# Attention scores: one fp32 matmul of 32 rows per head, in place of block-diagonal keys in three passes

## What was changed

The columns of wq and wk are regrouped on the host, so that the 128 rows of query group g hold head g of each of the four old groups, 32 rows each. Keys and queries stay fp32 and aren't split; the zero blocks and low parts go away. The eight heads of a half of a tile are eight fp32 matmuls of 32 rows, 128 weight columns and 77 moving columns; they alternate between two row tiles of the array, and each row tile writes its own PSUM bank. The first half of the scores of tile 0 moves behind all the queries and two transposes of x, and the order on ScalarE and VectorE at the start is changed with it.

```diff
--- before.py
+++ after.py
@@ -83,8 +83,7 @@
         wp_lo = sb("wp_lo", [P, DC, D], F32R)
         wfc_t = sb("wfc_t", [P, DC, F], BF16)
         wpj_t = sb("wpj_t", [P, FC, D], BF16)
-        keys_hi = sb("keys_hi", [P, G, GK], F32R)
-        keys_lo = sb("keys_lo", [P, G, GK], F32R)
+        keys = sb("keys", [P, G, KEYS], F32)
         pairs = sb("pairs", [P, G * NPT * (GV + P)], F32)
 
         vals = pairs[:, 0:G * NPT * GV].rearrange("p (g c n) -> p g c n", g=G, c=NPT)
@@ -100,8 +99,7 @@
         xn = sb("xn", [P, QT, D], F32)
         xn_hi = sb("xn_hi", [P, DC, QT * P], F32R)
         xn_lo = sb("xn_lo", [P, DC, QT * P], F32R)
-        q_hi = sb("q_hi", [P, 2, G, QT * P], F32R)
-        q_lo_first = sb("q_lo_first", [P, G, QT, P], F32R)
+        q = sb("q", [P, 2, G, QT * P], F32)
         prob = sb("prob", [P, 2, SC], F32)
         o_rows = sb("o_rows", [P, D], F32)
         o_hi = sb("o_hi", [P, G, P], F32R)
@@ -143,8 +141,6 @@
         b_raw, b_rest = b_stage[:, 0, :], b_stage[:, 1, :]
         b_terms = b_stage[:, 2:4, :].rearrange("p k n -> p (k n)").bitcast(BF16)[:, 0:3 * P].rearrange("p (k n) -> p k n", n=P)
 
-        q_lo = [q_lo_first[:], wq_lo[:].rearrange("p t (g n) -> p g t n", n=P)]
-
         hq_t = prob[:].rearrange("p a b -> p (a b)")[:, 0:F].bitcast(BF16).rearrange("p (s c n) -> p s c n", s=2, c=FC)
         xn2 = xn[:, 0:2, :]
 
...
@@ -368,8 +364,6 @@
 
             rstd1(0)
             rstd1(1)
-            nc.gpsimd.memset(keys_hi[:].bitcast(F32), 0.0).then_inc(zeroed, 1)
-            nc.gpsimd.memset(keys_lo[:].bitcast(F32), 0.0).then_inc(zeroed, 1)
             nc.gpsimd.memset(v_rows[:], 1.0).then_inc(zeroed, 1)
             nc.gpsimd.memset(vals, 0.0).then_inc(zeroed, 1)
             nc.gpsimd.memset(b_rows[:], 0.0).then_inc(zeroed, 1)
@@ -431,7 +425,7 @@
 
             def evacuate_q(half, g, b):
                 act.wait_ge(q_done, half * G + g + 1)
-                nc.scalar.copy(q_hi[:, half, g, :], bank[b]).then_inc(q_hi_ready, 1)
+                nc.scalar.copy(q[:, half, g, :], bank[b]).then_inc(q_ready, 1)
 
             def exponentials(t, first, groups):
 
@@ -501,25 +495,23 @@
                 evacuate_xn(t)
             upper_wq(0)
             act.wait_ge(k_done, 1)
-            act.wait_ge(zeroed, 4)
-            for h in range(HG):
-                rows = slice(h * HD, (h + 1) * HD)
-                nc.scalar.mul(keys_hi[rows, :, h * KEYS:(h + 1) * KEYS],
-                              bank[K_BANK][rows, 0:GK].rearrange("p (g k) -> p g k", g=G),
-                              float(HD) ** -0.5).then_inc(keys_hi_ready, 1)
+            nc.scalar.mul(keys[:], bank[K_BANK][:, 0:GK].rearrange("p (g k) -> p g k", g=G),
+                          float(HD) ** -0.5).then_inc(keys_ready, 1)
             upper_wq(1)
             evacuate_q(0, 0, 0)
             evacuate_q(0, 1, 1)
-            act.wait_ge(zeroed, 6)
+            act.wait_ge(zeroed, 4)
             act.wait_ge(v_done, 1)
             nc.scalar.copy(v_rows[0:KEYS, :, 0:HD], bank[V_BANK][0:KEYS, :].rearrange("k (h d) -> k h d", h=HEADS)
                            ).then_inc(v_rows_ready, 1)
+            evacuate_q(0, 2, 2)
+            evacuate_q(0, 3, 3)
+            evacuate_xn(QT)
+            evacuate_xn(QT + 1)
             exponentials(0, 0, 1)
-            evacuate_q(0, 2, 2)
+            evacuate_xn(QT + 2)
             exponentials(0, 1, 1)
-            evacuate_q(0, 3, 3)
-            for t in range(QT, TILES):
-                evacuate_xn(t)
+            evacuate_xn(QT + 3)
             act.wait_ge(wp_loaded, 16)
             nc.scalar.copy(wp_hi[:], wp_raw).then_inc(wp_hi_ready, 1)
             for t in range(TILES):
@@ -609,13 +601,6 @@
                 nc.vector.tensor_tensor(wq_lo[:, :, part], wq_raw[:, :, part], wq_hi[:, :, part].bitcast(F32),
                                         ALU.subtract).then_inc(wq_lo_ready, 1)
 
-            def lower_q(half, g, b):
-
-                dve.wait_ge(q_hi_ready, half * G + g + 1)
-                nc.vector.tensor_tensor(q_lo[half][:, g], bank[b].rearrange("p (t n) -> p t n", n=P),
-                                        q_hi[:, half, g, :].bitcast(F32).rearrange("p (t n) -> p t n", n=P),
-                                        ALU.subtract).then_inc(q_lo_ready, 1)
-
             def bias_added(t, hf):
 
                 cols = slice(hf * HH * KEYS, (hf + 1) * HH * KEYS)
@@ -742,26 +727,14 @@
                 moments1(pair)
             lower_wq(1)
 
-            dve.wait_ge(zeroed, 5)
-            for h in range(HG):
-                rows, cols = slice(h * HD, (h + 1) * HD), slice(h * KEYS, (h + 1) * KEYS)
-                dve.wait_ge(keys_hi_ready, h + 1)
-                nc.vector.scalar_tensor_tensor(keys_lo[rows, :, cols],
-                                               bank[K_BANK][rows, 0:GK].rearrange("p (g k) -> p g k", g=G),
-                                               float(HD) ** -0.5, keys_hi[rows, :, cols].bitcast(F32),
-                                               ALU.mult, ALU.subtract).then_inc(keys_lo_ready, 1)
-            lower_q(0, 0, 0)
-            lower_q(0, 1, 1)
             for t in range(QT, TILES):
                 normalize1(t)
+            for hf in range(2):
+                weight_maxima(0, hf)
+            scale_weights(0)
+            lower_xn(QT)
             bias_added(0, 0)
             maxima(0, 0)
-            for hf in range(2):
-                weight_maxima(0, hf)
-            lower_q(0, 2, 2)
-            scale_weights(0)
-            lower_q(0, 3, 3)
-            lower_xn(QT)
             lower_xn(QT + 1)
             bias_added(0, 1)
             lower_xn(QT + 2)
@@ -804,8 +777,6 @@
                     if early:
                         weight_maxima(late, 0)
                     weight_maxima(late, 1)
-                for g in Q_AT.get(t, ()):
-                    lower_q(1, g, g % 2)
                 if late:
                     scale_weights(late)
                 if t == TILES - 1:
@@ -883,17 +854,17 @@
 
             def scores(t, hf):
                 half, i = t // QT, t % QT
-                rows = slice(i * P, (i + 1) * P)
+                tokens = slice(i * P, (i + 1) * P)
                 at_least(pe, biased, 2 * (t - 1) + hf + 1)
                 if hf == 1:
                     at_least(pe, wchunk_out, 2 * chunks_before(t - 1))
-
-                pe.wait_ge(q_lo_ready, 2 * G if half else 2 * hf + 2 if t == 0 else G if t < 3 else G + 2)
-                for g in (2 * hf, 2 * hf + 1):
-                    dst = bank[g][:, 0:GK]
-                    nc.tensor.matmul(dst, q_hi[:, half, g, rows], keys_hi[:, g, :], start=True, stop=False)
-                    nc.tensor.matmul(dst, q_hi[:, half, g, rows], keys_lo[:, g, :], start=False, stop=False)
-                    last = nc.tensor.matmul(dst, q_lo[half][:, g, i], keys_hi[:, g, :], start=False, stop=True)
+                pe.wait_ge(keys_ready, 1)
+                pe.wait_ge(q_ready, 2 * G if half else G if t < 3 else G + 2)
+                for g in range(G):
+                    for b in (2 * hf, 2 * hf + 1):
+                        rows = slice(b * HD, (b + 1) * HD)
+                        last = nc.tensor.matmul(bank[b][:, g * KEYS:(g + 1) * KEYS], q[rows, half, g, tokens],
+                                                keys[rows, g, :], start=True, stop=True, tile_position=(b * HD, 0))
                 last.then_inc(s_done, 1)
 
             def transpose_probs(t, g):
@@ -1014,14 +985,13 @@
                 last = nc.tensor.matmul(bank[V_BANK][0:KEYS, :], ctx_sb[:, c, :], wv_raw[:, c, :],
                                         start=c == 0, stop=c == DC - 1)
             last.then_inc(v_done, 1)
-            pe.wait_ge(keys_lo_ready, HG)
-            scores(0, 0)
             pe.wait_ge(wq_hi_ready, 2)
             for g in range(G // 2, G):
                 queries(0, g, g)
-            pe.wait_ge(keys_lo_ready, HG)
+            pe.wait_ge(keys_ready, 1)
             transpose_xn(QT)
             transpose_xn(QT + 1)
+            scores(0, 0)
             pe.wait_ge(v_rows_ready, 1)
             transpose_xn(QT + 2)
             transpose_xn(QT + 3)
@@ -1129,7 +1099,9 @@
     batches, length, dim = x.shape
     parts = CORES // batches
     rows = length // parts
-    whole = {"wq": np.asarray(L0_xattn_wq_w).T, "wk": np.asarray(L0_xattn_wk_w).T,
+    grouped = [np.asarray(w).T.reshape(dim, HEADS // 4, 4, -1).transpose(0, 2, 1, 3).reshape(dim, dim)
+               for w in (L0_xattn_wq_w, L0_xattn_wk_w)]
+    whole = {"wq": grouped[0], "wk": grouped[1],
              "wv": np.asarray(L0_xattn_wv_w).T, "wp": np.asarray(L0_xattn_proj_w).T,
              "proj_b": L0_xattn_proj_b, "w_fc": L0_ffn_w_fc, "b_fc": L0_ffn_b_fc,
              "w_proj": L0_ffn_w_proj, "b_proj": L0_ffn_b_proj}
```

(8 more changed lines are left out.)

## What the kernel has to compute

```python
qp = (layernorm(x) @ wq.T).reshape(B, N, 16, 32) * 32 ** -0.5      # N = 2048, 512 columns
kp = (ctx @ wk.T).reshape(B, 77, 16, 32)
vp = (ctx @ wv.T).reshape(B, 77, 16, 32)
attn = softmax(einsum('bnhd,bmhd->bhnm', qp, kp) + attn_bias)
x = x + einsum('bhnm,bmhd->bnhd', attn, vp).reshape(B, N, 512) @ wp.T + proj_b
x = x + lowprec_linear(gelu(lowprec_linear(layernorm(x), w_fc, b_fc)), w_proj, b_proj)
```

## The kernel as it stood

| what | value |
|---|---|
| time, median of 3 runs | 218.47 us (218.0 to 218.65) |
| the profiled execution's own time | 217.89 us |
| its span on the slowest core | 215.3 us (cores: 211.2 to 215.3) |
| busy: TensorE, VectorE, ScalarE, GpSimd | 93%, 74%, 58%, 71% of the span |
| chain that ended last | PE 82%, DVE 5%, issue 4%, DMA 3%, ACT 2%, POOL 2% |

### Its profile

How to read it: one execution, slowest core, us unless ns; L and a number is a source line. 1 busy time by engine, 2 the same in 40 slices (tenths; PEclk the granted TensorE clock), 3 DMA queues, 4 the chain that set the end, 5 groups by cost and what they waited for, 6 DMA issues and landing times.

```text
span 215.3 us, 4468 instructions; the slowest of 8 cores (211.2 to 215.3 us)
## 1 busy us (share of the span) xinstructions
PE 200.5 (93%) x1320; PEld 149.6 (69%) x1320; DVE 159.1 (74%) x248; ACT 124.9 (58%) x274; POOL 152.3 (71%) x135
## 2 busy tenths in 40 slices
PE   5559999979899999999999999999999999999884
PEld 5459858978888988989999858765454545545441
DVE  2599287798734949789797866979998987754841
ACT  0061515789728637778897978638445746346430
POOL 2398400797907588979888908496999999979550
PEclk9955699999999999999999999999999999999999
DMA  5999997138035081853500000000010101101021
GB/s 131 267 289 320 323 291 223 24 122 290 25 89 223 2 312 24 292 193 122 195 3 2 5 0 0 3 0 0 5 50 0 50 3 49 49 3 49 0 84 63
DMA packets 10781, 22.47 MB, mean 104 GB/s; under 512 B 2525, under 2 KB 3591, under 8 KB 10247
## 3 DMA queue, kind: packets, MB, share of 16 engines
q1 hardware_dynamic: 10759, 22.20, 32.3%
HBM read 19.91 MB, written 2.12 MB: 102 GB/s over the span
## 4 chain that ended last, share of the span: by engine, by line
PE 82%; DVE 5%; issue 4%; DMA 3%; ACT 2%; POOL 2%; SPq 1%; DVEq 0%; ACTq 0%; POOLq 0%
PE psum L971 13%; PE psum L990 10%; PE psum L919 10%; PE psum L909 5%; PE psum L874 4%; PE psum L877 4%; PE psum L881 3%; PE psum L969 3%; PE psum L1006 3%; PE psum L980 3%; PE psum L941 3%; PE psum L935 3%; PE psum L936 3%; DMA x_all<-x 3%; PE psum L950 2%
## 5 line engine op out<-in xcount | busy, mean ns | idle before, releaser
L327 POOL TENSOR_TENSOR hid<-hid,hmag 128x2048 f32<-128x2048 f32 x8 | 29.2, 3650 | 28.8 <-DVE hmag L674 28.8
L442 ACT ACTIVATE prob<-prob,nmx 128x77 f32<-128x77 f32 x128 | 34.7, 357 | 2.1 <-DVE nmx L634 2.1
L971 PE MATMUL psum<-wfc_t,xn 128*128 128x512 bf16 x128 | 32.8, 379 | 0.0
L492 ACT COPY prob<-psum 128x1024 bf16<-128x1024 bf16 x16 | 16.1, 1014 | 24.4 <-PE psum L980 24.4
L330 POOL TENSOR_TENSOR hq<-hid,hmag 128x2048 bf16<-128x2048 f32 x8 | 29.2, 3649 | 1.5 <-POOL hid L327 0.5
L990 PE MATMUL psum<-wpj_t,prob 128*128 128x512 bf16 x128 | 29.3, 379 | 0.0
L410 POOL TENSOR_TENSOR hq<-hid,hmag 128x512 bf16<-128x512 f32 x24 | 27.0, 1152 | 2.2 <-DVE hid L727 2.2
L919 PE MATMUL psum<-pairs 103*128 103x132 f32 x192 | 25.1, 279 | 1.1 <-DVE xn_lo L602 0.7
L919 PEld LDWEIGHTS psum<-pairs 103*128 103x128 f32 x192 | 23.0, 190 | 2.3 <-issue 1.9
L971 PEld LDWEIGHTS psum<-wfc_t,xn 128*128 128x128 bf16 x128 | 12.5, 98 | 13.8
L990 PEld LDWEIGHTS psum<-wpj_t,prob 128*128 128x128 bf16 x128 | 12.2, 98 | 14.0 <-issue 1.3
(11 more groups left out here) (112 smaller groups left out, 447.8 us busy)
## 6 DMA issues: line engine op xcount, KB each, us to landing
bias_in<-bias SPq DMA_DIRECT2D x8, 616.0 KB, 7.6
hid<-w_fc SPq DMA_DIRECT2D x4, 1024.0 KB, 11.1
hid<-w_proj SPq DMA_DIRECT2D x4, 1024.0 KB, 6.0
x_all<-x SPq DMA_DIRECT2D x8, 256.0 KB, 7.9
out<-x_all SPq DMA_DIRECT2D x8, 256.0 KB, 2.0
wfc_t<-wk SPq DMA_DIRECT2D x1, 1024.0 KB, 8.1
wpj_t<-wq SPq DMA_DIRECT2D x2, 512.0 KB, 10.3
wfc_t<-wv SPq DMA_DIRECT2D x1, 1024.0 KB, 13.5
```

The lines of the kernel that those rows point to most:

```text
L327: nc.gpsimd.tensor_tensor(w, w, magic, ALU.add).then_inc(wchunk_sum, 1)
L442: last = nc.scalar.activation(part, part, ACT.Exp, bias=nmx[:, t % 2, h:h + 1])
L492: nc.scalar.copy(hq_t[:, t % 2, hf * (FC // 2):(hf + 1) * (FC // 2), :].rearrange("p a b -> p (a b)"), bank[T4_BANK + hf].bitcast(BF16)).t ...
L971: last = nc.tensor.matmul(bank[k], xq_t[:, t % 2, c, :], wfc_t[:, c, k * D:(k + 1) * D], start=False, stop=c == DC - 1)
```

## Forecast, written ahead of the run

TensorE was taken to set the pace where the change acts, with fp32 weight loads binding the scores. 218.5 + 1.5 (changes between tiled and full-array work) + 1 (later first softmax) = 221 us, 80% range 213.5 to 232.5.

## Measured

Run time went up by 3.0%.

The kernel after takes 224.68 us (224.0 to 225.05) beside 218.55 us for the kernel before: ratio 1.0298, 95% interval 1.027 to 1.0327, so slower by 3%, about 6.1 us. Ratios and intervals are of the fast executions alone, so they aren't quite the quotients of the medians (one of the six executions of the kernel before took 246.09 us in a slower state). The span of the profiled execution goes from 215.3 to 222.5 us.

A forecast was written before the change was run, and what follows sets the result against it.

The forecast's parts named there:

- TensorE sets the pace of the steady part: From 97 to 107 us TensorE is busy for the whole 10.00 us, so score time added or removed moves the end.
- Sixteen pairs of weight load and matmul per half of a tile's scores, bound by fp32 weight loads of 128 columns, the two row tiles side by side: Scores: 16 pairs per half, about 0.105 us each at full clock; side by side 0.84 us, no gain, no loss.
- 0.05 to 0.1 us per half for changing to tiled work and back, 1.5 us in all: Scores: nearly full overlap, with 0.05 to 0.1 us lost per half changing between tiled and full-array work, about +1.5 us.
- 1 us at the start for a first softmax that begins later: Start: scores(0,0) moves behind all queries, delaying the first softmax; TensorE busy 7.42 of 9 us there, estimated +1 us.
- Removed VectorE work gains little: VectorE: the low parts of queries and keys go away, little of that on the path; no size given.
- The way to 214 us: Scores: tiles overlap and 32-row loads don't bind, a half takes 0.52 us, total about 214 us; chance of faster 0.36.
- the 232 us of loads one after another: Scores: 16 pairs one after another take 1.68 us per half, +13 us over 16 halves; range top 232.5 us.

## Afterwards

### Why the prediction was right in its direction and wrong in its size

The prediction was 221 us, 2.5 us slower; the kernel became 6.1 us slower. The main cause of the measured outcome is the order at the start: with the regrouped weights every score needs all four query groups, so the first softmax, which had been hidden under the queries of the last two groups, begins behind them. With this order alone, block-diagonal keys kept, the kernel took 222.54 us, some 4 of the 6.1 us. The remaining 2 or so come from the changes between row tiles and full array in the steady part (the tiles of attention behind the first), which is 2.75 us longer in the trace.

- **TensorE sets the pace of the steady part: right.** One tile of it went from 10.18 to 10.77 us at full clock, with TensorE busy in all of it in both kernels.
- **Sixteen pairs of weight load and matmul per half of a tile's scores, bound by fp32 weight loads of 128 columns, the two row tiles side by side: right.** The starts in the trace come in pairs 6 to 7 ns apart, one pair every 0.112 us: 8 x 0.112 = 0.89 us beside the 0.84 forecast. With the heads of one row tile behind one another a half took 1.55 us in place of 1.05 and the kernel 241.91 us. The Trainium skill, "TensorE: Matmul & The Clock Gate", section "LDWEIGHTS (loading the stationary operand)", says that a load of 32 rows by 128 columns costs as much as one of 128 rows. The records agree: 187 ns here, 188 ns for the queries' 128 rows.
- **0.05 to 0.1 us per half for changing to tiled work and back, 1.5 us in all: the first term that was mis-sized.** No row of the kernel before priced it. The half itself took 1.05 us (0.20 above the three passes), and the three transposes behind it 0.50 in place of 0.33, since the next change shows there: 0.37 us per half, 12 x 0.37 = 4.4 us in the steady part. Of these 2.75 remain in the span, because other steps became shorter (the first products of most tiles 0.68 us in place of 0.80, and some waits). One added change there and back in each half cost 0.25 us without the transpose that forced it, and on a core that had no further half clock from it the span became 4.2 us longer (226.6 beside 222.4 us). The Trainium skill, "TensorEngine Tiling (Array Packing)", section "Key Properties", says that changing the tiling mode drains TensorE; the trace agrees, with 0.20 us between the starts of the last full-array transpose and the first row-tile matmul, where neighbouring transposes lie 0.11 us apart.
- **1 us at the start for a first softmax that begins later: the second and larger term that was mis-sized.** It was estimated from TensorE's idle time there (7.42 busy of 9.00 us). But the wait grew: from the last query to the first transpose of outputs it is 17.05 us in place of 11.35. Of these 5.7 us more, 1.2 come back in front of the last query, from where the first scores have moved; 4.5 are lost. About 3 us are the softmax itself: with the order of the start alone, a core that kept the full clock there still needed 15.20 us (0.85 of it the moved scores). The rest goes with the clock, which the prediction left out. TensorE, with 4.84 of 7.20 us busy from 40.0 to 47.2 us, was granted half clock from 45.8 to 52.6 us: twelve products of values took 2.98 us, beside 1.59 at full clock.
- **What the clock costs at the end is about 1 us; why the slowest core doesn't give it back stays open.** With idle transposes put into TensorE's waits for the first softmax no core fell to half clock near 45 us, and two cores that didn't fall later either took 220.9 and 221.3 us, beside 221.6 to 222.5 us on cores of the kernel after that had been at half clock as long before the softmax. The kernel took 225.19 us, no less: two other cores fell at 57 us. Moving ScalarE's copy of 1.90 us out of the start's path gained nothing that can be told (224.42 us).
- **Removed VectorE work gains little: nothing in the traces speaks against it.** In the kernel after VectorE waits 7.73 us at one stretch for the copies of x at the start. No run tests it alone.
- **The way to 214 us (32-row loads that don't bind): didn't happen**, nor did the 232 us of loads one after another. With all four row tiles in one block the steady part did come back to that of the kernel before (74.90 beside 75.20 us), and the kernel took 222.02 us: the start's loss alone.

### What to carry to other kernels

Before regrouping operands, ask what the first consumer needs: if it needed a part of a long product and now needs all of it, the work that was hidden under the rest of the product moves to the path, and an engine that looked full waits. Row tiles paid here when neighbouring instructions went to different row tiles and when the work was in few, long blocks: each way there and back cost 0.25 to 0.37 us, as much as two or three rounds of row-tile matmuls (0.112 us). And when a block between two dependent steps shrinks, look for the wait that it covered.

### What was not expected of the hardware

- Four row tiles run side by side with fp32 weight loads as well as two do: 32 records in 1.06 us, 16 in 1.05.
- The clock fell in steady parts in which TensorE was never idle, once the scores were cut by more changes or went through one row tile at a time: stretches of 3.4 to 6.9 us at half clock (0.51 and 0.53 in the rows), none of which the kernel after shows there. No run here separates whether the row-tile matmuls or the changes bring it about. With the scores as in the kernel after and idle transposes at the start, two cores had one such stretch too, from 57 us on, about 3 us behind the last long wait.
- Where half clock comes differs from core to core in one execution: with the start's order alone three cores of eight had it near 45 us and five didn't, with 15.20 us against 16.80 for the same work. The first stretch at half clock, in the keys and the first queries, differs as well: in the kernel before it lasted about 7 us on three cores, which took 211.2 to 211.7 us, and about 14 us on the other five, which took 214.1 to 215.3 us.
